# The scan's increments laid out column by column, and 7 of 16 states weighted by GpSimd

### What is the reference?

```python
def step(s, inp):
    d, u_i, b_i, c_i = inp
    s = s * jnp.exp(d[..., None] * A) + (d * u_i)[..., None] * b_i[:, None, :]
    y = jnp.einsum('bdn,bn->bd', s, c_i)
    return (s, y)
...
_, ys = lax.scan(step, s0, inputs)
y = jnp.moveaxis(ys, 0, 1) + u * D_skip
```

### What was edited?

`dtu` and `dbu` keep their size, but each holds column 0 of half 0, column 0 of half 1, column 1 of half 0, and so on. The GpSimd product that makes `dtu` writes each half with a step of two elements. The product that makes `dbu` then runs over 512 columns with two elements in each; its row B operand has step 0 along the innermost axis (length 2), where before it had step 0 over the halves. The scan of a half reads `dbu` with a step of two elements. `APART` lists 7 states where it listed 5, so GpSimd makes 56 products of `seen` and VectorE 72, where it was 40 and 88.

```diff
--- before.py
+++ after.py
@@ -1092,7 +1092,7 @@
 LAST_STEP = POST + (2 * SEQS - 1) * STATES + 16
 
 
-APART = (2, 5, 8, 11, 15)
+APART = (1, 3, 5, 8, 10, 12, 15)
 
 
 SKIPS = (11, 12)
@@ -1190,6 +1190,8 @@
         conv = state
         low = c_all
         rest = dtu[:, 1]
+        dtu_by_column = dtu[:].rearrange("p a h c -> p a (h c)").rearrange("p a (c h) -> p a c h", h=2)
+        dbu_by_column = dbu[:].rearrange("p a h c -> p a (h c)").rearrange("p a (c h) -> p a c h", h=2)
         b_rows = nc.dram_tensor("ssm_b_rows", (2 * STATES, ALL), F32, kind="Internal").ap()
         size = seen
         pair = [ring.enter_context(nc.psum_tensor(f"ssm_bank{n}", [P, 2, CH], F32)) for n in range(4)]
@@ -1541,7 +1543,8 @@
                 pool.wait_ge(s["dt"], done(t))
                 if t >= 2:
                     pool.wait_ge(r["dbu"], up_to((t - 1) * STATES - 1))
-                nc.gpsimd.tensor_tensor(dtu[:, t % 2], dt[:, :, t * CH:(t + 1) * CH], u[:, :, t * CH:(t + 1) * CH],
+                nc.gpsimd.tensor_tensor(dtu_by_column[:, t % 2].rearrange("p c h -> p h c"),
+                                        dt[:, :, t * CH:(t + 1) * CH], u[:, :, t * CH:(t + 1) * CH],
                                         ALU.mult).then_inc(r["dtu"], 1)
 
             increments(0)
@@ -1556,8 +1559,8 @@
                     pool.wait_ge(b_loaded[i % B_RING], 16 * (i // B_RING + 1))
                     if real(i - RING):
                         pool.wait_ge(r["state1"], up_to(i - RING))
-                    nc.gpsimd.tensor_tensor(dbu[:, i % RING], dtu[:, t % 2],
-                                            b_all[:, i % B_RING:i % B_RING + 1, :].broadcast_to([P, 2, CH]), ALU.mult
+                    nc.gpsimd.tensor_tensor(dbu_by_column[:, i % RING], dtu_by_column[:, t % 2],
+                                            b_all[:, i % B_RING].unsqueeze(2).broadcast_to([P, CH, 2]), ALU.mult
                                             ).then_inc(r["dbu"], 1)
                 j = i - 2
                 if real(j) and j % STATES in APART:
@@ -1656,7 +1659,7 @@
                         dve.wait_ge(r[f"da{half}"], up_to(i))
                         start = 0.0 if t % 2 == 0 else carry[:, n, half:half + 1]
                         nc.vector.tensor_tensor_scan(state[:, i % RING, half], bank[DA0 + half][:],
-                                                     dbu[:, i % RING, half], start, ALU.mult, ALU.add
+                                                     dbu_by_column[:, i % RING, :, half], start, ALU.mult, ALU.add
                                                      ).then_inc(r[f"state{half}"], 1)
                 j = i - 1
                 if real(j) and j % STATES not in APART:
```

### What did one profiled run look like?

One profiled execution on the slowest core, in us unless ns is written; L12 is line 12 of the kernel. 1 busy time (PEld: TensorE's weight loads), 2 busy tenths in 40 slices (PEclk: granted clock), 3 DMA queues, 4 the chain that ended last, 5 costly groups with the idle time before them and its releaser, 6 DMA issues.

```text
span 1551.1 us, 23691 instructions
## 1 busy us (share of the span) xinstructions
PE 1347.4 (87%) x8128; PEld 732.7 (47%) x8128; DVE 1207.2 (78%) x1755; ACT 1025.0 (66%) x1732; POOL 916.1 (59%) x476
## 2 busy tenths in 40 slices
PE   6786888687589889989988889999999999999987
PEld 2245677232133333333333455555555655555553
DVE  2895444378899999999995788888888888888862
ACT  4463344588545655555553788888889888888863
POOL 0357234002699999999982566555665565566540
PEclk9786899899899999999998999999999999999999
DMA  3401211101344334345531211111202121211100
GB/s 106 126 14 35 62 54 40 58 24 36 90 109 106 98 101 115 101 127 155 170 93 23 49 42 35 26 44 28 48 16 49 29 49 29 48 42 35 35 22 28
DMA packets 68188, 96.89 MB, mean 62 GB/s; under 512 B 13754, under 2 KB 28516, under 8 KB 67812
## 3 DMA queue, kind: packets, MB, share of 16 engines
q1 hardware_dynamic: 64612, 90.11, 21.9%
q0 software_dynamic: 2304, 4.74, 0.9%
q10 hardware_dynamic: 1152, 0.53, 0.1%
HBM read 63.86 MB, written 8.41 MB: 47 GB/s over the span
## 4 chain that ended last, share of the span: by engine, by line
PE 43%; DVE 16%; ACT 11%; issue 6%; POOL 2%; DMA 0%; DVEq 0%; ACTq 0%; SPq 0%; POOLq 0%
DVE ssm_state L1658 8%; PE at_two L1979 7%; PE glu_bank L1915 5%; DVE ssm_seen L1667 5%; PE at_one L2075 5%; ACT home_dt L2184 4%; PE glu_bank L1896 4%; PE ssm_bank L1340 4%; PE at_two L1957 4%; PE at_two L2009 3%; PE at_one L1987 3%; PE glu_bank L1941 2%; PE ssm_bank L1374 2%; POOL ssm_dbu L1559 2%; PE ssm_bank L1383 1%
## 5 line engine op out<-in xcount | busy, mean ns | idle before, releaser
L2194 POOL TENSOR_TENSOR at_direct<-at_direct,home_u 128x1024 f32<-128x1024 f32 x64 | 151.1, 2361 | 276.0 <-DVE home_u L2285 276.0
L1559 POOL TENSOR_TENSOR ssm_dbu<-ssm_dtu,ssm_b_all 128x1024 f32<-128x1024 f32 x128 | 298.5, 2363 | 23.8 <-DMA ssm_b_all<-ssm_b_rows 20.4
L1488 ACT ACTIVATE ssm_bank<-home_dt,ssm_decay 128x512 f32<-128x512 f32 x256 | 175.0, 691 | 155.9 <-DVE ssm_state L1658 154.2
L1340 PE MATMUL ssm_bank<-ssm_seen,ident 128*128 128x512 f32 x512 | 250.5, 614 | 30.3 <-DVE ssm_seen L1667 21.6
L1340 PEld LDWEIGHTS ssm_bank<-ssm_seen,ident 128*128 128x128 f32 x512 | 96.1, 194 | 152.8 <-issue 93.0
L1658 DVE TENSOR_TENSOR_SCAN ssm_state<-ssm_bank,ssm_carry,ssm_dbu 128x512 f32<-128x512 f32 x128 | 155.5, 1270 | 0.7 <-POOL ssm_dbu L1559 0.7
L1658 DVE TENSOR_TENSOR_SCAN ssm_state<-ssm_bank,ssm_dbu 128x512 f32<-128x512 f32 x128 | 147.6, 1206 | 4.1 <-POOL ssm_dbu L1559 2.9
L1979 PE MATMUL at_two<-home_u,at_hs 128*128 128x512 f32 x256 | 126.5, 617 | 7.6 <-ACT at_kT L2122 5.5
L2199 POOL TENSOR_TENSOR home_z<-home_z,at_inv 128x1024 f32<-128x1024 f32 x64 | 121.6, 1900 | 18.7 <-DVE at_inv L2296 18.7
L2322 DVE TENSOR_REDUCE at_peak<-at_scores 128x8 f32<-128x1024 f32 x64 | 78.2, 1223 | 62.3 <-PE at_scores L2042 51.0
L2205 POOL TENSOR_TENSOR at_direct<-at_direct,at_rnorm 128x1024 f32<-128x1024 f32 x64 | 122.0, 1906 | 0.2
(11 more groups left out here) (270 smaller groups left out, 3152.8 us busy)
## 6 DMA issues: line engine op xcount, KB each, us to landing
ssm_b_all<-ssm_b_rows SPq DMA_DIRECT2D x128, 256.0 KB, 3.4
at_v_mix<-at_v SPq DMA_DIRECT2D x112, 128.0 KB, 2.4
ssm_c_all<-ssm_b_rows SPq DMA_DIRECT2D x40, 256.0 KB, 3.6
at_hs<-branch SPq DMA_DIRECT2D x64, 128.0 KB, 2.3
moe_w<-in_moe_w SPq DMA_DIRECT2D x16, 256.0 KB, 6.0
home_z<-moe_to_experts SPq DMA_DIRECT2D x36, 64.5 KB, 1.8
x<-in_x SPq DMA_DIRECT2D x8, 256.0 KB, 3.5
branch<-moe_from_experts SPq DMA_DIRECT2D x8, 256.0 KB, 4.2
```

What stands on the lines that cost most here:

```text
L1340: last = nc.tensor.matmul(bank[Y0 + half][:], ident[:], seen[:, n % 2, half], start=n == 0, stop=n == STATES - 1)
L1488: nc.scalar.activation(bank[DA0 + half][:], chunk_of(dt[:, half], t), ACT.Exp, scale=decay[:, half, n:n + 1]).then_inc(r[f"da{half}"], 1)
L1559: nc.gpsimd.tensor_tensor(dbu[:, i % RING], dtu[:, t % 2], b_all[:, i % B_RING:i % B_RING + 1, :].broadcast_to([P, 2, CH]), ALU.mult).then ...
L2194: nc.gpsimd.tensor_tensor(direct[:, n % TURNED], direct[:, n % TURNED], crossed[n % 2], ALU.add).then_inc(s["added"], 1)
```

### How fast was the old version?

| | |
|---|---|
| time, median of 3 runs | 1536.89 us (1534.42 to 1537.1) |
| span of the profiled execution | 1551.1 us |
| TensorE (PE) busy | 1347.4 us, 87% |
| VectorE (DVE) busy | 1207.2 us, 78% |
| ScalarE (ACT) busy | 1025.0 us, 66% |
| GpSimd (POOL) busy | 916.1 us, 59% |
| scans | 395.5 us (first start) to 817.1 us (last start) |

### Faster or slower?

Change in run time: +0.30%.

With the change the kernel takes 1541.41 us (median of five runs, 1537.87 to 1542.23), against 1536.89 us before: the ratio is 1.0030, with a 95% interval of 1.0017 to 1.0044. It became about 4.5 us slower, where 1521 us had been forecast.

A forecast was written before the change was run, and what follows sets the result against it. VectorE was taken to bound the scan: 391.4 us of load plus 14 us of earlier idle time, about 406 us, 17 to 19 less, with other stages unchanged. Forecast 1521 us, range 1514 to 1558.

The forecast's parts named there:

- VectorE's load falls by 19.2 us: In the scan, 16 products at 1.202 us each leave VectorE for GpSimd, taking VectorE's load to 391.4 us.
- The scan does not mind reading its increments with a step of 8 bytes: VectorE's scan, 1.206 us for 512 elements, is bound by its recurrence, so no change was expected from the step.
- An increment costs 1.90 us: GpSimd's 128 increments in the scan fall from 2.358 us each, saving 58.6 us and leaving GpSimd about 375 us.
- this case: Only half the operand's cost goes: increments 2.13 us, GpSimd about 404 us plus waits, scan stage about as long as before.
- The stage takes the larger of the two loads, plus the idle time of before: In the scan, VectorE stays the limit: 391.4 us plus 14 us idle, about 406 us, 17 to 19 less.
- The way to the other side: Repeat of two saves nothing: GpSimd 433.2 us plus some 12 of waits, scan stage 445, kernel near 1557; slower overall 0.33.

### Why was the prediction wrong?

The change lays the scan's increments out column by column, so that GpSimd reads every number of row B twice in a row, and moves two more of 16 states' products from VectorE to GpSimd. Forecast were 1521 us; measured were 1541.4 us, 4.5 us slower than before.

- **VectorE's load falls by 19.2 us.** Right: its products fell from 105.7 to 86.0 us.
- **The scan does not mind reading its increments with a step of 8 bytes.** Right in what was measured: 1.206 us before, 1.203 us after, for 512 elements. The page "DVE: opcode table, instruction layouts, handler registers and perf-mode slots" of the Trainium skill says in section 6 (Datapath and trigger behaviour) that the built-in scan routes its result back to an earlier stage and runs at half throughput; the trace agrees, as a product of twice as many elements (1024) takes 1.20 us, the same as a scan of 512.
- **An increment costs 1.90 us, as a product of the same shape with a repeated operand does in the attention stage.** Wrong in size: it costs 2.14 us. That product repeats a number 128 times. Measured on its own, a repeat of 2 took 2.14 us, of 4 2.03, of 8 2.00, of 16 1.94 and of 64 1.91, against 2.37 us with none: a repeat of two saves half. The prediction had named this case (2.13 us each, GpSimd busy for 404 us, "about as long as before"), and built its forecast on the other, from a row that showed only the long repeat. GpSimd was in fact busy for 403.7 us. The page "GPSIMD Engine Reference" of the Trainium skill, section 3.1, explains the two-input product by its two read streams sharing a port, at about 2.6 cycles per element against 1.8 at best; the fall from 2.37 to 1.90 us with one operand repeated goes in that direction, and no run here shows the port itself.
- **The stage takes the larger of the two loads, plus the idle time of before.** Wrong, and this is the step that failed first, since it fails even with the price put right. It carried VectorE's 14 us of idle time over unchanged; in the changed kernel they came to 38.9 us. With only 16 numbers of row B read, each repeated 64 times (so that the kernel no longer computes the reference), the increment cost 1.91 us, GpSimd had 53.5 us to spare before its products, VectorE had 19 us less to do than before, and the kernel took 1539.0 us, 1.9 us above before.

**The main cause** of the loss is which seven of the 16 states GpSimd weights, and the waits that this puts into VectorE's way. VectorE lost 19.7 us of work and gained 24.8 us of idle time (38.9 instead of 14.1). With the same number of states but others (2, 4, 6, 9, 11, 13, 15 instead of 1, 3, 5, 8, 10, 12, 15) the kernel took 1531.8 us at the increment's real price of 2.14 us, 5.7 us below before instead of 4.5 above. With the others and the increments at 1.91 us together it took 1517.8 us, 19.6 us below before: the forecast's sum (17 to 19 us less), met once both of its wrong steps were made true. Neither alone is enough. The cheaper increment by itself is worth 2.4 us with the states of the change (1541.4 to 1539.0) and 14 us with the others.

How the wait comes about, for the late states, is seen in the timeline. In one chunk GpSimd ends its product of state 10 at 631.4 us; TensorE's sum of it stands in the queue ahead of the MLP's last product, which ends at about 636.9; ScalarE's activation of that stands ahead of its decays of state 14, which start at 637.5; and VectorE, ready at 636.5, scans at 638.3. With states 10 and 12 on GpSimd, VectorE has no product of its own (1.2 us) between the scans 11 and 12 and between 13 and 14, just where ScalarE is late. This wait for decays came to 17.6 us in the changed kernel, 0.9 us before, and 0.9 us with the states moved. A lower clock of TensorE is not needed for it: in a chunk where its granted clock stayed at 1.00, VectorE waited 0.64 and 1.50 us for these decays. For the early states, GpSimd's product of state 3 waits for TensorE (3.24 us in one chunk), which first waits for VectorE's gating of the chunk before and then projects it; GpSimd then has the product dt times u of the next chunk to make (2.37 us) before increment 8, and VectorE waits for that increment (2.11 us in the same chunk). In the last chunk, without that product, VectorE did not wait there. With the increment at 1.91 us, moving only the late states (9, 11, 13 instead of 8, 10, 12) brought 9.2 us, only the early ones (2, 4, 6 instead of 1, 3, 5) 10.7, both 21.2. At the real price moving only the late ones brought 3 us by the medians, which the overlapping intervals do not tell from nothing, so there the share of each is open.

- **The way to the other side.** Forecast was that the layout saves nothing and the kernel ends near 1557 us. The seven states on the old layout took 1554.8 us, so that figure was nearly right, but not all of its path: GpSimd's work was spread beyond the scan, and of VectorE's waits there 19.8 us were for decays, beside 23.2 us for increments. And the layout did save, 5.3 us by itself with the old five states (1531.8 us). The change is a gain of 5.3 us and a loss of 9.6 us on top of it, which a forecast of one sum could not show.

### What carries over to other kernels?

Where four engines run in step through rings of two to four buffers, moving work off the fullest one is worth what it takes away only if no engine's queue then puts a wait in the place of the work: look up, for every item moved, what stands behind it in the in-order queues of the others, and whether the engine that is relieved still has something to do just where the next input comes late. A cheap price read from one form of an access holds for that form; between a repeat of 2 and one of 64 lie 0.23 us of 2.14. And when a change has two halves, sum them apart: here the half that was meant only to pay for the other was the gain.

### What did the runs show of the hardware?

- GpSimd's product of 128x1024 float32 elements costs 2.37 us with an operand whose repeat lies in an outer axis, and 2.14, 2.03, 2.00, 1.94, 1.91 and 1.90 us with each number repeated 2, 4, 8, 16, 64 and 128 times innermost. The order b0 b1 b0 b1, where no neighbours are equal, costs 2.14 us as well, which I had not expected.
- Its write with a step of two elements (the product dt times u, eight times) took 2.376 us against 2.358 in the kernel before, and 2.368 with the old layout and seven states: no price that matters.
- An engine busy for little more than half of the stretch (ScalarE, 230 of 431 us) was what VectorE waited for most, 17.6 us: in the chunk shown, the decays started only behind an activation that had waited 2.97 us for TensorE.
